# Attention sums carried by the products with v, and a sort of the rows through DRAM

**Profiler page.** One profiled execution on the slowest core, in us unless ns is written; L12 is line 12 of the kernel. 1 busy time (PEld: TensorE's weight loads), 2 busy tenths in 40 slices (PEclk: granted clock), 3 DMA queues, 4 the chain that ended last, 5 costly groups with the idle time before them and its releaser, 6 DMA issues. The chain is left out here.

```text
span 4132.0 us, 83353 instructions
## 1 busy us (share of the span) xinstructions
PE 3267.9 (79%) x32545; PEld 1839.5 (45%) x32545; DVE 2096.6 (51%) x4489; ACT 1534.7 (37%) x3081; POOL 843.7 (20%) x883
## 2 busy tenths in 40 slices
PE   4999557865999699948999997997488886599744
PEld 2555344532555344425555553442255552355433
DVE  2666372322444422225555552225699997365452
ACT  2434202212333222223433443335688783244410
POOL 1111006812110144422212111330100000211003
PEclk7999678976899699968999997999599998799857
DMA  2211006311121233312222211222200002222023
GB/s 76 69 51 45 7 24 179 45 31 53 53 59 37 68 97 95 97 42 44 48 41 41 49 18 46 71 69 77 71 12 7 12 7 83 64 60 58 23 56 106
DMA packets 256356, 226.00 MB, mean 55 GB/s; under 512 B 100762, under 2 KB 207012, under 8 KB 251716
## 3 DMA queue, kind: packets, MB, share of 16 engines
q1 hardware_dynamic: 242884, 210.67, 19.3%
q0 software_dynamic: 13120, 10.27, 1.8%
HBM read 161.03 MB, written 59.81 MB: 53 GB/s over the span
## 5 line engine op out<-in xcount | busy, mean ns | idle before, releaser
L624 ACT ACTIVATE att_prob<-att_slot 128x768 f32<-128x768 f32 (+1 forms) x384 | 283.9, 740 | 456.2 <-PE att_slot L517 311.4
L730 DVE TENSOR_REDUCE att_neg<-att_slot 128x6 f32<-128x768 f32 (+1 forms) x384 | 329.8, 862 | 241.6 <-PE att_slot L492 147.4
L1202 DVE TENSOR_REDUCE att_neg<-att_slot 128x6 f32<-128x768 f32 x256 | 244.4, 956 | 228.4 <-PE att_slot L998 224.8
L1123 ACT ACTIVATE att_prob<-att_slot 128x768 f32<-128x768 f32 x256 | 207.6, 811 | 331.1 <-PE att_slot L1012 331.0
L2838 PE MATMUL e_g_ps<-main_hT,e_in_gate_w 128*128 (+1 forms) x528 | 269.8, 596 | 3.4 <-PEq L1819 2.2
L2850 PE MATMUL e_out_ps<-e_hid,e_in_down_w 128*128 128x512 f32 x528 | 266.4, 595 | 1.7 <-POOL e_hid L2884 1.7
L2884 POOL TENSOR_TENSOR e_hid<-e_mid,e_weight 128x512 f32<-128x512 f32 x128 | 162.2, 1267 | 228.2 <-PE e_out_ps L2850 136.5
L2897 DVE TENSOR_TENSOR e_mid<-e_act,e_u_ps 128x512 f32<-128x512 f32 x128 | 88.2, 689 | 227.9 <-PE e_u_ps L2841 218.2
L1718 DVE TENSOR_TENSOR ssm_moved<-ssm_kept,ssm_feed_ps 128x256 f32<-128x256 f32 x512 | 188.0, 405 | 8.5 <-PE ssm_feed_ps L1593 8.2
L1712 DVE SCALAR_TENSOR_TENSOR ssm_kept<-ssm_decay_ps,ssm_states 128x256 f32<-128x256 f32 x512 | 189.7, 408 | 1.0 <-DVE ssm_states L1723 0.5
L475 PE MATMUL att_slot<-att_mask_t,att_ident_b 128*128 128x256 bf16 x768 | 151.3, 279 | 44.5 <-DVE att_neg L730 38.6
(11 more groups left out here) (513 smaller groups left out, 6644.5 us busy)
## 6 DMA issues: line engine op xcount, KB each, us to landing
e_weight<-spread_rows SPq DMA_DIRECT2D x256, 128.0 KB, 3.0
stack_rows<-att_parts SPq DMA_DIRECT2D x192, 96.0 KB, 2.3
e_weight<-spread_rows SPq DMA_DIRECT2D x64, 256.0 KB, 3.2
att_qst<-stack_rows SPq DMA_DIRECT2D x96, 96.0 KB
att_kst<-stack_rows SPq DMA_DIRECT2D x96, 96.0 KB
att_qst<-stack_rows SPq DMA_DIRECT2D x96, 64.0 KB
att_kst<-stack_rows SPq DMA_DIRECT2D x96, 64.0 KB
diff_q<-att_parts SPq DMA_DIRECT2D x64, 96.0 KB, 1.9
```

The lines of the kernel that those rows point to most:

```text
L624: act.activation(prob[(k // 2) % 2][:, 2 * (k % 2):2 * (k % 2) + 2, :], x[:, :, 0:SW], ACT.Exp, scale=SCALE).then_inc(sem("exped"), 1)
L730: dve.tensor_reduce(neg[:, 2 * k:2 * k + 2, :], x, AX.X, ALU.max, negate=True).then_inc(sem("maxed"), 1)
L1123: act.activation(prob[(k // 2) % 2][:, 2 * (k % 2):2 * (k % 2) + 2, :], slot_of("t", k)[:, :, 0:SW], ACT.Exp, scale=SCALE).then_inc(sem("e ...
L1202: dve.tensor_reduce(neg[:, :, k, :], x, AX.X, ALU.max, negate=True).then_inc(sem("maxed"), 1)
```

**Old kernel.**

- time, median of 3 runs: 4131.96 us (4131.77 to 4139.48)
- time of the profiled execution / its span: 4134.11 us / 4132.0 us
- granted TensorE clock, mean: 0.88
- PE busy: 3267.9 us (79%)
- PE weight loads: 1839.5 us (45%)
- DVE busy: 2096.6 us (51%)
- ACT busy: 1534.7 us (37%)
- POOL busy: 843.7 us (20%)

**Task.**

```
scores = einsum('bhtd,bhsd->bhts', q, k) * scale        # masked
attn   = softmax(scores)                                # exp(s - max) / sum(exp(s - max))
out    = einsum('bhts,bhsd->bhtd', attn, v) @ Wo
```

**Patch.** The tile with the v weights now has, for each head, eight columns of v and eight of ones, so one product yields a head's eight rows and eight copies of its sum. The `sums` products are gone. A set of products of four heads fills one half of the accumulator (two sets each), so products and sums stand on different rows. SP writes the evacuated accumulator to DRAM and reads it back with products and sums on equal rows, in `sort`; the reciprocal waits for that, and it, the normalisation and the guard come one pair of heads later. The rows of the output weights are permuted to fit on the host.

```diff
-        v_pad = [st.sb(f"v_pad{i}", [P, VT, 4, 4, 40]) for i in range(2)]
+        v_pad = [st.sb(f"v_pad{i}", [P, VT, 4, 2, 4, 2 * HD]) for i in range(2)]
+        o_in_rows = st.sb("o_in_rows", [P, 2, SEQ])
...
-            for b in range(NBATCH):
-                stack(b, b % NSTACK)
+            def sort(e):
+                sp.wait_ge(sem("evacuated"), e + 1)
+                if e >= 1:
+                    sp.wait_ge(sem("o_read"), 64 * e)
+                    sp.wait_ge(sem("normed"), e + 1)
+                sp.dma_start(o_rows[:, :, :, :].rearrange("i k d c -> (i k d) c"),
+                             o_sb[:, :, :].rearrange("p b c -> p (b c)")).then_inc(sem("o_written"), 16)
+                sp.wait_ge(sem("o_written"), 16 * (e + 1))
+                for k in (1, 0):
+                    for b in range(2):
+                        sp.dma_start(o_in_rows[64 * b:64 * b + 64, k, :], o_rows[:, k, :, SEQ * b:SEQ * b + SEQ]
+                                     ).then_inc(sem("o_read"), 16)
+
+            for s in range(NBATCH + 4):
+                if s >= 4:
+                    sort(s - 4)
+                if s < NBATCH:
+                    stack(s, s % NSTACK)
...
+            for i in range(2):
+                ones = v_pad[i][:, :, :, :, 0:4:3, HD:2 * HD].rearrange("p t i b k d -> p (t i b) k d")
+                pool.memset(ones, 1.0).then_inc(sem("consts_set"), 1)
...
-                        mm = pe.matmul(o_ps[rows, 0, cols], v[:, t, i, own], pr, start=(j == 0 and t == 0),
-                                       stop=(j == 3 and t == VT - 1))
+                        mm = pe.matmul(o_ps[rows, j // 2, cols], v[:, t, i, own], pr, start=(j % 2 == 0 and t == 0),
+                                       stop=(j % 2 == 1 and t == VT - 1))
                 mm.then_inc(sem("o_done"), 1)
-            def sums(j):
-                own = ones[:, :, :].rearrange("p g c -> p (g c)")[:, 32 * j:32 * j + 32]
-                for t in range(1 if band else 2):
-                    for i in range(4):
-                        rows = slice(32 * i, 32 * i + 32)
-                        mm = pe.matmul(o_ps[rows, 1, P * t:SEQ], own, prob[j % 2][:, i, SEQ * t:SEQ * t + SEQ - P * t],
-                                       start=(j == 0 and t == 0), stop=(j == 3 and (band or t == 1)))
-                mm.then_inc(sem("summed"), 1)
...
-                        if k >= 2 and k % 2 == 1:
-                            sums(k // 2 - 1)
...
                     values(b, bp, 3)
-                    sums(3)
...
                     if later(e, 1):
-                        act.wait_ge(sem("normed"), after(e - 1, 1, 2))
+                        act.wait_ge(sem("o_written"), after(e - 1, 16, 16))
                     act.activation(o_sb[:, :, :], o_ps[:, :, 0:SEQ], ACT.Copy).then_inc(sem("evacuated"), 1)
...
             def divide(e):
-                dve.wait_ge(sem("evacuated"), after(e, 1, 1))
-                dve.reciprocal(rec[:, :], o_sb[:, 1, :]).then_inc(sem("inverted"), 1)
+                dve.wait_ge(sem("o_read"), after(e, 64, 64))
+                dve.reciprocal(rec[:, :], o_in_rows[:, 1, :]).then_inc(sem("inverted"), 1)
...
-                dve.tensor_tensor(o_norm[:, :], o_sb[:, 0, :], rec[:, :], ALU.mult).then_inc(sem("normed"), 1)
+                dve.tensor_tensor(o_norm[:, :], o_in_rows[:, 0, :], rec[:, :], ALU.mult).then_inc(sem("normed"), 1)
...
-                    if e is not None and k == 1:
+                    if e is not None and k == 2:
                         divide(e)
-                    if e is not None and k == 2:
+                    if e is not None and k == 3:
                         normalise(e)
-                    if e is not None and k == 3 and nan_guard:
+                    if e is not None and k == 4 and nan_guard:
                         guard(e)
```

```diff
+            for b in range(NBATCH + 3):
                 r = b % NSTACK
+                if b >= 3:
+                    sort(b - 3)
+                if b >= NBATCH:
+                    continue
...
-                    if e is not None and k in (1, 3, 4, 5):
-                        invert(e, (1, 3, 4, 5).index(k))
+                    if e is not None and k in (2, 3, 4, 5):
+                        invert(e, (2, 3, 4, 5).index(k))
```

More of the change, by code:

```diff
@@ L267, in _, with attention_stage @@
                 dve.wait_ge(dve_shifted, NBATCH // 4)
-def attention_stage(nc, name, src, w, consts, scratch, finish, band=False, nan_guard=False):
+def attention_stage(nc, name, src, w, consts, scratch, o_rows, finish, band=False, nan_guard=False):
     with ExitStack() as ctx:
@@ L297, in attention_stage @@
         pick = st.sb("pick", [P, NH, P], BF16)
-        ones = st.sb("ones", [P, 4, 40])
         hb = [st.sb(f"hb{i}", [P, KLEN]) for i in range(NSTACK)]
@@ L323, in attention_stage @@
         names = ("w_loaded consts_set h_copied q_done k_done roped rotated hi_cut rest_made mid_cut lo_cut written "
-                 "stacked s_done maxed combined m_hi m_cut m_turned m_copied t_done exped o_done summed evacuated "
+                 "stacked s_done maxed combined m_hi m_cut m_turned m_copied t_done exped o_done evacuated o_written o_read "
                  "inverted normed clipped guarded v_done v_copied out_done out_biased updated").split()
@@ L329, in attention_stage @@
                  (ident_b[:, :], w["ident_b"]), (pick[:, :, :], w["pick"]), (mask_s[:, :], w["mask_s"]),
-                 (mask_t[:, :], w["mask_t"]), (ones[:, :, :], w["ones"])]
+                 (mask_t[:, :], w["mask_t"])]
         if band:
@@ L335, in attention_stage @@
         NLOAD = 16 * len(loads)
-        NSET = 3 + (2 * NSTACK if band else 0)
+        NSET = 5 + (2 * NSTACK if band else 0)
         NROPE = 2 if band else 4
@@ L385, in stack @@
                             sp.dma_start(to, of).then_inc(sem("stacked"), 16)
-            for b in range(NBATCH):
-                stack(b, b % NSTACK)
+            def sort(e):
[15 more added lines that the diff above has]
+                    stack(s, s % NSTACK)
             sp.wait_ge(sem("stacked"), NBATCH * NREAD)
+            sp.wait_ge(sem("o_read"), 64 * NBATCH)
         @block.gpsimd
@@ L396, in _ @@
             for i in range(2):
-                pool.memset(v_pad[i][:, :, :, :, :], 0.0).then_inc(sem("consts_set"), 1)
+                pool.memset(v_pad[i][:, :, :, :, :, :], 0.0).then_inc(sem("consts_set"), 1)
             pool.memset(m_parts[:, :, :, :], 0.0).then_inc(sem("consts_set"), 1)
+            pool.wait_ge(sem("consts_set"), NSET - 2)
+            for i in range(2):
+                ones = v_pad[i][:, :, :, :, 0:4:3, HD:2 * HD].rearrange("p t i b k d -> p (t i b) k d")
+                pool.memset(ones, 1.0).then_inc(sem("consts_set"), 1)
             pool.wait_ge(sem("consts_set"), NSET)
@@ L523, in values @@
                     pe.wait_ge(sem("evacuated"), after(b - 1, 1, 1))
-                v = v_pad[bp % 2][:, :, :, :, :].rearrange("p t i g c -> p t i (g c)")
+                v = v_pad[bp % 2][:, :, :, :, :, :].rearrange("p t i b k c -> p t i (b k c)")
                 own = slice(32 * j, 32 * j + 32)
@@ L612, in step @@
                 if e is not None:
-                    act.wait_ge(sem("summed"), after(e, 4, 4))
                     act.wait_ge(sem("o_done"), after(e, 4, 4))
                     if later(e, 1):
-                        act.wait_ge(sem("normed"), after(e - 1, 1, 2))
+                        act.wait_ge(sem("o_written"), after(e - 1, 16, 16))
                     act.activation(o_sb[:, :, :], o_ps[:, :, 0:SEQ], ACT.Copy).then_inc(sem("evacuated"), 1)
@@ L621, in step @@
                         if k % 2 == 0 and (k >= 4 or later(b, 1)):
-                            act.wait_ge(sem("summed"), after(b, 4, k // 2 - 1))
+                            act.wait_ge(sem("o_done"), after(b, 4, k // 2 - 1))
                         x = slot[(2 + 2 * k) % 3]
@@ L636, in step @@
                     for t in range(VT):
-                        act.activation(v_pad[r % 2][:, t, :, :, 0:HD],
-                                       slot[2][:, 0, t * P:(t + 1) * P].rearrange("p (i g d) -> p i g d", g=4, d=HD),
+                        act.activation(v_pad[r % 2][:, t, :, :, 0:4:3, 0:HD].rearrange("p i b k d -> p (i b) k d"),
+                                       slot[2][:, 0, t * P:(t + 1) * P].rearrange("p (n k d) -> p n k d", k=2, d=HD),
                                        ACT.Copy).then_inc(sem("v_copied"), 1)
@@ L747, in _, with diff_attention_stage @@
             dve.wait_ge(sem("updated"), NBATCH + 1)
-def diff_attention_stage(nc, name, src, w, consts, scratch, finish):
+def diff_attention_stage(nc, name, src, w, consts, scratch, o_rows, finish):
     with ExitStack() as ctx:
@@ L787, in diff_attention_stage @@
         v_in = [st.sb(f"v_in{i}", [P, 2, 8, HD]) for i in range(NSTACK)]
-        v_pad = [st.sb(f"v_pad{i}", [P, 2, 2, 2, 4, 40]) for i in range(2)]
```

(93 more changed lines are left out.)

**Effect.** The kernel now needs 5.9% more time.

The changed kernel takes 4375.12 us, median of 4 runs (4371.81 to 4386.29), against 4131.86 us (4 runs): a ratio of 1.0587, 95% interval [1.0567, 1.0608]. It is 243 us slower, with 8,751 fewer instructions (74,602 against 83,353). The profiled execution took 4386.29 us, its span is 4384.4 us.

The account below looks back on a forecast made before the run. Attentions were taken as bound by a TensorE-VectorE loop in which reductions free score slots. Three plain stages at +13 us, -25 us in the differential one and +22 us of last trips gave +36 us: 4168 us, range 4085 to 4220.

Parts of the forecast that it names:

- the size of the stall: Plain attentions: VectorE waits some 2.9 us for the rows, delaying the fourth reduction by about 3.6 us a step.
- sums removed, three plain attentions: Removed products with ones save about 1.45 us a step, the moved reciprocal some 0.8 us: about 34 us a stage.
- trip, three plain attentions: Waiting for sorted rows costs 47 us over 13 steps of each plain attention, plus about 5.5 us at its end.
- sums removed, differential attention: Differential attention: about 1.7 us a step is gained, 25 us in all; sorting fits into the idle queue.
- trip, differential attention: One trip at the end of the differential attention that nothing hides, about 5.5 us.
- The trip through DRAM: Behind the stacking reads: write landing 2.3 us, four reads of 0.35 us issue each, 2.3 us more; rows about 322.0.
- The savings, subtracted from the stalls: Each plain attention: 47 us of delay against about 34 us saved, +13 us; third reduction taken about 2 us earlier.
- the unhidden last trips: Each of four attention stages ends with a trip that nothing hides, about 5.5 us: +22 us.

**Why the prediction was wrong.**

The main cause: reciprocals that wait for the sorted rows stop VectorE between two reductions, and the reductions are what frees TensorE's score slots. VectorE stood 212.3 us there in the plain attentions (43 waits of 4.9 us) and 37.5 us in the differential one; of these, 41 and 26 us stand with the last two batches of an attention, where nothing hides the trip. With the reciprocals moved back behind the sixth pair of heads (in the differential attention by one pair) and every DMA kept, the kernel took 4141.13 us instead of 4375.12; with every DMA issued but not waited for, 4087.55 us.

The direction and the mechanism were forecast: rows that come after the third reduction, a wait of VectorE, a delayed fourth reduction. The step that failed is the size of the stall. 3.6 us a step of plain attention were forecast and about 6 came (6.1 in layer 0, (390.7 - 305.6 - 6.4) / 13). In the differential attention no stall was forecast and a gain of 25 us, and it became 49.4 us longer. A kernel without the trip (4071.45 us) splits the miss, in us, from the lengths of the four attentions:

| | forecast | measured | miss |
|---|---|---|---|
| sums removed, three plain attentions | -102 | -71 | 31 |
| trip, three plain attentions (47 + 5.5 each) | +157.5 | +262 | 105 |
| sums removed, differential attention | -25 | +5 | 30 |
| trip, differential attention | +5.5 | +44 | 39 |
| sum | +36 | +241 | 205 |

1. *The trip through DRAM, put at 6.05 us from the queue's last stacking read to the rows.* To the start of the reciprocal it took 7.1 to 8.8 us in layer 0's 13 steps in which stacking and sorting meet, about 8 in the mean. The start was foreseen: in the step at 289 us the third reduction ended 3.6 us after the queue was free, forecast 3.15 us. Two terms were too small. Each of the four reads was given the 0.35 us of issue of a stacking read, but they took 0.63 us each (2.50 us for four in most steps). And the write was given the 2.3 us of a stacking write, but in these steps it landed after 2.6 to 4.2 us, 3.4 in the mean; with the last three batches, where no stacking stands beside it, after 2.0 us. That issue differs by form could be seen in the kernel before, where eight reads of the differential attention's v took 5.34 us of the queue, 0.67 us each. In the step at 289 us the fourth reduction came 5.0 us late (308.13, against 302.17 + 0.98 in the usual rhythm) instead of 3.6 us.

2. *The savings, subtracted from the stalls.* 47 us of delay less 34 us of savings were to leave +13 us in a plain attention. The delayed step closes a loop of its own: stacking write, stacking reads, write of the sort, reads of the sort, reciprocal, reduction, products, exponential, last cut, next stacking write. One turn is 24.5 us (289.00 to 313.52); over layer 0's last eleven turns the mean rose from 20.9 us before to 24.7 us, the longer steps at the edge of the program's loop included. TensorE's work is not on that loop beyond the pair behind the reciprocal. With the sums of the plain attentions put back the kernel took 4367.87 us, no more than without them, and the wait for rows shrank from 212.3 to 143.5 us: what a saving gives, a longer wait takes back. The subtraction was sound in its form all the same, since the 3.6 us had been reckoned with the third reduction about 2 us earlier. From rows of before the loop can be summed: 9.1 us from stacking write to free queue, 6.05 us of trip, 1.7 us of reciprocal, 5.0 us from the fourth reduction to the next stacking write, 21.9 us. That is 3.7 us more than the 18.2 us of a steady step without trip and sums, so the same stall. The measured 24.5 us are 0.5 us more in the stacking, 1.8 us in the trip and 0.4 us behind the reciprocal. Rows of the kernel before for the first and the last of these terms:

```profile
306.85 2.54 SPq L375 DMA_DIRECT2D stack_rows<-att_parts  x4
321.88 0.96 DVE L730 TENSOR_REDUCE att_neg<-att_slot 128x6 f32<-128x768 f32 x1 [0.44 <-PE att_slot L492]
326.87 2.54 SPq L375 DMA_DIRECT2D stack_rows<-att_parts  x4
```

3. *TensorE's clock, not in the forecast.* After 5.3 us of waiting the granted clock is 0.50 and the pair of mask products takes 0.61 us instead of 0.39; over layer 0's attention the granted clock is 0.85 instead of 0.99. The Trainium skill, "TensorE: Matmul & The Clock Gate", section "HAM oscillation — how this bites in real kernels", tells of a kernel whose every tile starts cold, that is at the lower clock, behind a DMA wait; the trace agrees in the steps with a wait. Its price here is small: from the end of the reciprocal to ScalarE's cut of the middle bf16 part (311.60) it is 3.4 us in layer 0's steps with a wait, and 2.7 us in the two steps of the same attention without one, so about 0.7 us a step.

4. *The differential attention, put at -25 us.* It became 49.4 us longer. Without any trip it is 5 us longer than before, though TensorE is busy 510 us in it instead of 585: its removed sums had stood beside other waits. These are waits ahead of TensorE's mask products, in the kernel before and in the one without the trip (us, times; products and their weight loads, which overlap, are both counted; of the products alone, the first line is 11.9 and 44.0 us):

```profile
  DVE att_neg L1202: 38.6, 75
...
  ACT att_y_sb L1138: 6.8, 14
  DVE main_xT L2944: 5.7, 14
```

```profile
  DVE att_neg L1220: 116.1, 178
...
  ACT att_y_sb L1156: 17.8, 14
  DVE main_xT L2962: 16.9, 14
```

The next product behind the last set of sums already waited 0.50 us for VectorE's cut of the maxima in a step of the kernel before, so that set could not give back its whole 0.8 us. Why the stage is 5 us longer and not only as long is not shown. And the free queue did not hide the trip: write, eight reads of 0.63 us issue each and landing took 10.7 us (2337.71 to 2348.42), so that the reciprocal waited 1.22 us and TensorE 2.51 us in one step. The trip and its wait cost 44 us here (693.8 against 649.4 us). 30 of them went when the reciprocals were moved back by one pair (663.5 us); the rest is about what the last trip cost. How much of the 30 us is clock (0.88 granted over the stage, 0.93 without the trip) is not shown.

5. *The savings of the plain attentions (34 us each) and the unhidden last trips (5.5 us each).* Without the trip the three stages were 27, 21 and 23 us shorter, 71 us of the forecast 102. From the last maxima to the last normalisation the four stages of the changed kernel took 6.4, 6.3, 15.4 and 6.5 us more than those of the kernel without the trip, 35 us instead of 22.

What the trip cost in a plain attention, 85 to 93 us between the changed kernel and the one without the trip, is thus 1.6 to 1.8 times the forecast 47 + 5.5 us. Layer 1 was taken as like the causal ones and lost most (71.8 us); why is not shown. With the reciprocals moved back the kernel still takes 70 us more than without the trip: 35 us are the last trips, and 24 us stand in the steps of layer 1, where the granted clock stays at 0.80 against 0.87 and VectorE hardly waits for rows (5 us); this is not resolved. Whether an earlier place of the sort in the queue, ahead of the stacking reads, would have hidden the trip was not tried.

**What to carry to other kernels.**

Before a wait is put into an engine that runs in order, ask what that engine frees for others, and place the wait behind as much of that work as the trip lasts: here a move by three pairs of heads (one in the differential attention) gave back 234 of 243 us, though only to the time of before: the trip still costs what the removed sums are worth (65 us in the kernel without the trip). The Trainium skill, "DMA: Bandwidth & Descriptors", section "Rules for kernel authors", has it as issuing the DMA early and waiting on its semaphore late; the 234 us bear it out here. And where a stall is forecast, sum the new loop from end to end, each DMA by the rows of its own form and beside the same traffic, and compare the sum with the old step; a saving on an engine that the loop does not pass through only lengthens the wait.

**What was not expected of the hardware.**

Issue times on one queue differ by form: a stacking read took 0.35 to 0.37 us of the queue engine, a sorting read of 64 KB from rows of 1 KB 0.63 us, the sorting write of 256 KB 0.36 us. A write of 256 KB landed after 2.6 to 4.2 us beside layer 0's stacking and after 2.0 us behind it. And with more products on TensorE, the plain attention of layer 0 had a higher granted clock and was no longer for it (0.93 and 385.7 us with the sums put back, 0.85 and 390.7 us without).
